# A decoder's second cross attention: normalization over two groups' turns, first sums behind the slots, first values made late

## The chip, the cores and the metric

One core of a Trainium2 chip runs the whole kernel in one launch. The metric is device time in microseconds. The kernel before took 1348.74 us (median of three runs, 1346.91 to 1352.60). Engines are named as in the profile: PE is TensorE's matmul, PEld its weight load, DVE is VectorE, ACT is ScalarE, POOL is GpSimd, SP issues DMAs.

## The reference, cut to what matters

Two decoder layers over 32 sequences of 128 tokens and 128 channels. The change lies in the second layer, in the memory stage and the differential cross attention behind it:

```
# memory (L1_attn), T = 128 tokens:   out + alpha * causal_decayed(out, W_write) @ W_read.T
x = layernorm(x + L1_attn(x))
# cross attention (L1_xattn): 16 heads, two softmaxes each, 77 keys
q, k, v = x @ Wq.T, ctx @ Wk.T, ctx @ Wv.T          # q, k: 32 heads of 4; v: 16 heads of 8
attn = softmax(q1 k1 / 2) v - lam * softmax(q2 k2 / 2) v
attn = attn * rsqrt(mean(attn^2 over the head) + eps) * subln_w * (1 - LAMBDA_INIT)
x = layernorm(x + attn @ Wp.T + bp)
x = layernorm(x + L1_ffn(x))                        # experts choose tokens: needs all of x
```

## The kernel before, in words

There is no planner: each engine has its own instruction stream, written out by hand stage by stage, and semaphores order the streams. The 32 sequences are 8 groups (`NG`) of 4 (`GB`).

**The memory stage** (`memory_*`) runs a loop over groups. Per group PE makes values (L1273), scores (L1280) and, one group behind, outputs (L1291). DVE masks the scores (L1335), adds the outputs to x (L169), takes the layer statistics (L140, L144) and normalizes (L157) two groups behind. After the loop PE turns all eight normalized groups into the transposed layout (`turn`, L165), and ACT copies them to `x_T`. Ahead of the loop the stage makes the first group's keys and values of the cross attention: `x1_tensor(early)` makes `k`, `V0`, `V1`, `V4` (V0 and V4 share PSUM bank 2), DVE copies the values away under a mask (`values_of`), and PE waits for these copies and for the combined weight `wc` (L1327) before the loop begins.

**The cross attention** (`x1_*`) runs turns, `w = -1` to `A_LAST - 1`, with `G, i = divmod(w, 4)`. In turn `w` PE works in four slots. A slot makes scores by query for sequence `w + 1` (`by_query`, two head groups `n`, each in two parts; a part 1 releases DVE's maximum, `peaks`, L986; three PSUM banks go round, so part 0 waits for the maximum three units earlier) and, between them, scores by key for sequence `w` (`by_key`, L896 and L893), of which ACT takes exponentials (`exponentials`, L1097 and L1101). Scores by key of slots 2 and 3 need the banks that ACT empties in slots 0 and 1. `values(w-1, att, summing)` multiplies the exponentials by the values (`summing` 0) or adds them up (`summing` 1), for the softmax halves `att` 0 and 1. `turn_peaks` turns the next sequence's maxima (split in three by POOL, L1176 to L1182) and ACT copies them (`peaks_in`, L1125): one copy per turn.

Between slot 3 and the last values each turn has two miscellaneous jobs (`misc_of`), which share banks 2 and 3 with the scores by key. They are the projections of coming groups (`q`, `k`, `V0`, `V1`, `V4`) and the end of past groups: ACT's `squares` (L1110, L1111), `rms` on PE (L849), DVE's `square_sum` (L1014), ACT's logarithm and exponential for the inverse root (L1073, L1075), DVE's `scaled_context` (L1021), `out` on PE (L853), `add_up` on DVE (L169, L140, L144), POOL's `layer_rstd` (L149, L151), DVE's `normalize` (L157), and `renew` (L165, copied by ACT at L1088), after which SP writes the group out. Logarithm and exponential stand together at the end of ACT's turn `i = 2`:

```
if job[0] == "rms":      # last in ACT's turn: Ln, then Exp, each with its table load
    misc(*job)
```

DVE waits for that exponential in slot 0 of the next turn. The last group ends in turns behind the last sequence, and the choice of tokens (`select_*`, L1893) starts when its `renew` is copied.

Of the kernel before, what the change touches and what calls it, by code (L numbers as in the profile page):

```python
# [20 lines left out]
def build(nc, D, out):  # L21
# [10 lines left out]
    with ExitStack() as ctx:  # L32
# [742 lines left out]
        A_LAST = NB + 6  # L775
# [51 lines left out]
        def x1_tensor(e, early=False):  # L827
# [122 lines left out]
            if early:  # L950
                for what in ("k", "V0", "V1", "V4"):
                    misc(-1, what, 0)
                return
            misc(-1, "q", 0)
            e.wait_ge(A.init, AB.init + 3)
            for w in range(-1, A_LAST):
# [7 lines left out]
                if valued:  # L964
                    values(w - 1, 0, 0)
                    values(w - 1, 0, 1)
# [5 lines left out]
                if valued:  # L972
                    values(w - 1, 1, 0)
# [5 lines left out]
        def x1_vector(e, early=False):  # L979
# [51 lines left out]
            if early:  # L1031
# [7 lines left out]
                for what in ("V0", "V1", "V4"):  # L1039
                    values_of(what, 0)  # L1040
# [25 lines left out]
        def x1_scalar(e, early=False):  # L1066
            def misc(what, G):
                src = ps[:, bank_of(what, G), :]
                if what not in ("q", "k", "rms", "renew"):
                    return  # L1070
                if what == "rms":
                    e.wait_ge(emptied(what, G), empties(what, G) + 1)
                    e.activation(a_rr[:, :], a_rr[:, :], ACT.Ln).then_inc(A.rms, 1)  # L1073
                    e.wait_ge(A.rms, AB.rms + 2 * G + 1)
                    e.activation(a_rr[:, :], a_rr[:, :], ACT.Exp, scale=-0.5).then_inc(A.rms, 1)  # L1075
# [11 lines left out]
                else:  # L1087
                    e.copy(x_T[:, group(G), :], bank4(bank_of(what, G))).then_inc(emptied(what, G), 1)  # L1088

# [140 lines left out]
        def x1_sync(e):  # L1230
            for G in range(NG):
# [3 lines left out]
                e.wait_ge(normed, NORMED["x1"] + G + 1)  # L1235
                e.dma_start(tokens_of(rows_d, G), x_tok[:, group(G), :]).then_inc(A.rows_out, 16)
                e.dma_start(tokens_of(sums_d, G), x_tok[:, group(G), :]).then_inc(A.sums_out, 16)
# [22 lines left out]
        def memory_tensor(e):  # L1260
            e.matmul(ps[:, 7, 0:P], W("w_write"), W("w_read"), start=True, stop=True).then_inc(Y.wc_full, 1)
            x1_tensor(e, early=True)
            for what in ("V1", "V4"):
                e.wait_ge(emptied(what, 0), empties(what, 0) + 1)
            e.wait_ge(Y.wc, YB.wc + 1)
            e.wait_ge(setup, EDGE)
            for G in range(NG + 1):
# [15 lines left out]
                if G >= 1:  # L1283
# [10 lines left out]
            for g in range(NG):  # L1294
                e.wait_ge(normed, NORMED["mem"] + g + 1)
                if g >= 2:
                    e.wait_ge(xT_free, RENEWED["mem"] + g - 1)
                turn(e, 6 + g % 2, x_tile(g)).then_inc(xT_full, 1)

        def memory_scalar(e):  # L1300
# [7 lines left out]
            for G in range(NG):  # L1308
                s = G % 2
                e.wait_ge(Y.v_full, YB.v_full + G + 1)  # L1310
                if G >= 2:
                    e.wait_ge(Y.out, YB.out + G - 1)
                e.copy(vC[:, s, :, :], bank4(s)).then_inc(Y.v, 1)
            for g in range(NG):
                e.wait_ge(xT_full, RENEWED["mem"] + g + 1)
                e.copy(x_T[:, group(g), :], bank4(6 + g % 2)).then_inc(xT_free, 1)

        def memory_vector(e):
# [4 lines left out]
            x1_vector(e, early=True)  # L1323
# [5 lines left out]
            for G in range(NG + 2):  # L1329
# [1029 lines left out]
```

## Time and profile before

| | us |
|---|---|
| median of three runs | 1348.74 (1346.91 to 1352.60) |
| the profiled execution | 1354.03 |
| its span, first to last instruction | 1352.2 |
| granted clock of TensorE, mean | 0.835 |
| PE, PEld, DVE, ACT, POOL busy over the span | 1012.1, 809.1, 752.6, 577.5, 616.8 |

The busy times are sums over stages with different limits, so the table names no bound. The memory stage stands from 726 to 774 us, the cross attention from 774 to 1126.6 us of the span, the choice of tokens and its experts behind it. A granted clock of 1.00 is 2.4 GHz, 0.50 is 1.2 GHz, and a value between is a stretch with both. "Idle before <- X" in a row is the time that the engine stood still before the instruction, and what ended it.

### The profile page before, as it was taken

What the parts mean: (1) busy time and instruction counts of PE and PEld (TensorE: products, weight loads), DVE (VectorE), ACT (ScalarE), POOL (GpSimd) and SP (SyncE); (2) the same over time, 40 slices, a digit from 0 to 9 for tenths busy, and PEclk for the clock granted to TensorE, in tenths of its full rate; (3) what the DMA queues carried; (4) which work ended last, traced back from release to release, by engine and by line L of the source; (5) the groups of instructions that cost most, each with busy time, mean ns of one, the idle gap of its engine ahead of it and who ended that gap; (6) DMA issues with size and microseconds to landing.
All of it is one profiled execution on the core that took longest, in us unless ns stands there. A gap on an engine that the chain in (4) does not pass through costs nothing. (4 is left out here: it accounts for less than half of the span.)

```text
span 1352.2 us, 32803 instructions
## 1 busy us (share of the span) xinstructions
PE 1012.1 (75%) x12748; PEld 809.1 (60%) x12748; DVE 752.6 (56%) x2060; ACT 577.5 (43%) x1141; POOL 616.8 (46%) x809
## 2 busy tenths in 40 slices
PE   8966788888666479999945799999999974118730
PEld 4443566665555279999934677777787753115420
DVE  3666678888687933333354834555555533752215
ACT  2334445555221067777756224555545450005410
POOL 0003455656442347777743534544555220056864
PEclk9978889999865579999975969999999996558775
DMA  9102100000001011111143000001111000002324
GB/s 390 42 1 84 48 25 25 25 25 2 2 24 39 1 32 47 47 47 50 44 131 137 23 2 3 23 21 40 40 41 40 19 18 16 1 6 41 42 32 130
DMA packets 42359, 61.01 MB, mean 45 GB/s; under 512 B 5329, under 2 KB 34516, under 8 KB 40800
## 3 DMA queue, kind: packets, MB, share of 16 engines
q1 hardware_dynamic: 31968, 45.78, 9.8%
q0 software_dynamic: 10240, 13.12, 4.6%
q8 instruction: 105, 1.72, 0.5%
q14 instruction: 46, 0.38, 0.1%
HBM read 44.21 MB, written 15.20 MB: 44 GB/s over the span
## 5 line engine op out<-in xcount | busy, mean ns | idle before, releaser
L986 DVE TENSOR_REDUCE x_peak<-ps 128x4 f32<-128x308 f32 x256 | 110.6, 474 | 123.6 <-PE ps L872 123.6
L697 POOL TENSOR_TENSOR x_d<-x_r,x_m 128x648 f32<-128x648 f32 x64 | 105.5, 1649 | 88.7 <-DVE x_m L560 87.6
L870 PE MATMUL ps<-x_kB,x_qT 32*128 32x256 f32 x512 | 133.3, 445 | 3.7 <-DVE x_peak L986 1.0
L896 PE MATMUL ps<-x_qT,x_kB 32*128 32x128 f32 (+1 forms) x1280 | 128.2, 317 | 6.1 <-ACT x_pT L1101 6.1
L149 POOL TENSOR_SCALAR veps<-mv 128x4 f32<-128x4 f32 x64 | 17.3, 270 | 224.9 <-DVE mv L144 224.8
L1729 DVE TENSOR_TENSOR tile_h<-tile_g,ps 128x512 f32<-128x512 f32 x72 | 49.5, 688 | 118.8 <-PE ps L1675 118.8
L1097 ACT ACTIVATE x_pT<-ps 128x512 f32<-128x512 f32 x128 | 76.3, 596 | 88.2 <-PE ps L893 87.7
L896 PEld LDWEIGHTS ps<-x_qT,x_kB 32*128 32x128 f32 (+1 forms) x1280 | 98.1, 188 | 9.4 <-ACT x_pT L1101 8.8
L648 ACT ACTIVATE x_pT<-ps 128x768 f32<-128x768 f32 x64 | 51.9, 811 | 104.1 <-PE ps L494 104.0
L1756 POOL DMA_INDIRECT moe_y<-tile_y,rt_dst x72 | 73.1, 1015 | 45.3 <-issue 30.6
L870 PEld LDWEIGHTS ps<-x_kB,x_qT 32*128 32x128 f32 x512 | 64.4, 194 | 32.6 <-issue 14.2
L1742 POOL DMA_INDIRECT tile_x<-moe_rows,rt_src x72 | 70.5, 979 | 27.4 <-issue 20.7
L494 PE MATMUL ps<-mats_sb,x_d 128*128 128x128 f32 x384 | 57.8, 289 | 31.5 <-POOL x_d L697 21.6
L872 PEld LDWEIGHTS ps<-x_kB,x_qT 32*128 32x128 f32 x512 | 77.6, 197 | 1.7
L1669 PE MATMUL ps<-tile_xT,tile_w 128*128 128x128 f32 x576 | 77.2, 277 | 1.1 <-ACT tile_xT L1697 1.1
L1675 PE MATMUL ps<-tile_xT,tile_w 128*128 128x128 f32 x576 | 76.9, 277 | 0.0
L1688 PE MATMUL ps<-expert_w,tile_h 128*128 x576 | 76.3, 275 | 0.0
L893 PE MATMUL ps<-x_mT,x_less 32*128 32x128 bf16 (+1 forms) x640 | 74.7, 220 | 0.0
L872 PE MATMUL ps<-x_kB,x_qT 32*128 32x52 f32 x512 | 74.0, 256 | 0.0
L1669 PEld LDWEIGHTS ps<-tile_xT,tile_w 128*128 128x128 f32 x576 | 70.9, 194 | 1.8 <-ACT tile_xT L1697 1.8
L494 PEld LDWEIGHTS ps<-mats_sb,x_d 128*128 128x128 f32 x384 | 42.6, 145 | 47.8 <-POOL x_d L697 40.8
L1675 PEld LDWEIGHTS ps<-tile_xT,tile_w 128*128 128x128 f32 x576 | 71.0, 194 | 0.0
(356 smaller groups left out, 2701.1 us busy)
## 6 DMA issues: line engine op xcount, KB each, us to landing
x_ctx<-ctx_win SPq DMA_DIRECT2D x8, 768.0 KB, 4.2
x_ctx<-ctx_rep SPq DMA_DIRECT2D x8, 720.0 KB, 4.9
moe_y<-moe_y SPq DMA_DIRECT2D x16, 256.0 KB, 3.5
expert_w<-w_T SPq DMA_DIRECT2D x3, 1024.0 KB, 9.6
x_T_sb<-x_T SPq DMA_DIRECT2D x2, 1024.0 KB, 7.8
x_tok_sb<-x_tok SPq DMA_DIRECT2D x1, 2048.0 KB, 14.2
expert_w<-gate_T SPq DMA_DIRECT2D x1, 2048.0 KB, 20.6
expert_w<-up_T SPq DMA_DIRECT2D x1, 2048.0 KB, 24.7
```

What stands on the lines that cost most here:

```text
L494: ins = e.transpose(ps[:, 4 + n, T * S:(T + 1) * S], c_d[:, u % 2, T, 4 * n:4 * n + 4, :].rearrange("p j k -> p (j k)"), ident)
L697: e.tensor_tensor(c_d[:, u % 2, :, :, 0:WIN], windows(u), c_m[:, u % 2, :].unsqueeze(1).unsqueeze(3).broadcast_to([P, 3, 8, WIN]), ALU.sub ...
L870: e.matmul(to[:, :, 0:64].rearrange("p j (t k) -> p j t k", t=2), q_g, first, start=True, stop=True)
L872: e.matmul(to[:, :, 64:SK], q_g, rest, start=True, stop=True).then_inc(A.nat_full, 1)
L893: ins = e.matmul(ps[0:rows_T, 2 + g, at * S:(at + 1) * S], keys_of(a_less, g, T), a_mT[32 * g:32 * g + 32, b % 2, :], start=False, stop=True)
L896: e.matmul(ps[0:rows_T, 2 + g, at * S:(at + 1) * S], keys_of(a_kB[:, G % 2, i, :], g, T), a_qT[32 * g:32 * g + 32, G % 2, i * S:(i + 1) * ...
L986: e.tensor_reduce(a_peak[:, b % 2, g, 4 * att:4 * att + 4], ps[:, QUERY_BANKS[u % 3], 0:4 * SK].rearrange("p (j k) -> p j k", j=4), AX.X, ...
L1097: ins = e.activation(a_pT[:, b % 2, gs, T:T + 2, :], ps[:, 2 + 2 * pair:4 + 2 * pair, 0:2 * S].rearrange("p g (t q) -> p g t q", t=2), ACT ...
L1669: ins = e.matmul(ps[:, bg, k * P:(k + 1) * P], tile_w[:, j % 2, 0, k * P:(k + 1) * P], xgT[:, j % NX, :], start=True, stop=True)
L1675: ins = e.matmul(ps[:, bg + 1, k * P:(k + 1) * P], tile_w[:, j % 2, 1, k * P:(k + 1) * P], xgT[:, j % NX, :], start=True, stop=True)
L1688: ins = e.matmul(ps[:, 4 + t % 2, 0:C], hT[:, t % 2, k * P:(k + 1) * P], chunk(down_f, k, at[t]), start=k == 0, stop=k == KC - 1)
L1756: e.indirect_dma_start(out=moe_y, out_offset=bass.IndirectOffsetOnAxis(ap=dst_i[:, t:t + 1], axis=0), in_=yS[:, t % NX, :], in_offset=None ...
```

## The change

- The jobs move: `out` from turn `(G+1, 3)` to `(G+2, 1)`, `normalize` and `layer_rstd` from `(G+2, 0)` to `(G+2, 2)`, `renew` from `(G+2, 1)` to `(G+2, 3)`. Two turns are added at the end.
- On ACT the logarithm goes to the end of the jobs of `(G+1, 3)`, ahead of `peaks_in`, and the exponential of the inverse root into turn `(G+2, 0)`, behind the softmax exponentials of slot 1. On DVE `scaled_context` goes to the end of slot 3 of that turn.
- `values(w-1, 0, 1)`, the first sums, goes from between slots 1 and 2 to behind the jobs.
- In slots 1 and 3 the first head group's part 1 goes ahead of the second head group's part 0.
- SP waits for a normalized group two rounds later, so that the loads of later context groups stand ahead of that wait.
- In the memory stage only the keys are made ahead of the loop. `V0`, `V1`, `V4` of the first group follow the loop's last output on PE; DVE copies them after its last normalization. The turns back to `x_T` go into the loop, three groups behind, on PE and ACT; the last three stand behind `V4` on PE.

```diff
-        A_LAST = NB + 6
+        A_LAST = NB + 8
@@ misc_of
-            jobs = ((("q", G + 1), ("V4", G)), (("V0", G + 1), ("renew", G - 2)),
-                    (("rms", G - 1), ("V1", G + 1)), (("out", G - 1), ("k", G + 2)))[i]
+            jobs = ((("q", G + 1), ("V4", G)), (("V0", G + 1), ("out", G - 2)),
+                    (("rms", G - 1), ("V1", G + 1)), (("renew", G - 2), ("k", G + 2)))[i]
@@ slot
-                if asked:
+                if asked and s % 2:
+                    by_query(w + 1, s, 0, 1)
+                    by_query(w + 1, s, 1, 0)
+                elif asked:
                     by_query(w + 1, s, 1, 0)
                     by_query(w + 1, s, 0, 1)
@@ x1_tensor, the turn
                 if valued:
                     values(w - 1, 0, 0)
-                    values(w - 1, 0, 1)
                 slot(w, 2)
                 slot(w, 3)
                 for job in misc_of(w):
                     if job:
                         misc(w, *job)
                 if valued:
+                    values(w - 1, 0, 1)
                     values(w - 1, 1, 0)
@@ x1_vector, the turn
-                    if s == 0 and i == 3 and 0 <= G - 1 < NG:
-                        scaled_context(G - 1)
-                if i == 0 and 0 <= G - 2 < NG:
+                    if s == 3 and i == 0 and 0 <= G - 2 < NG:
+                        scaled_context(G - 2)
+                if i == 2 and 0 <= G - 2 < NG:
                     normalize(e, LN_AT["x1"] + G - 2, G - 2, x_tile(G - 2), x_tile(G - 2)).then_inc(normed, 1)
@@ x1_scalar, the turn
-                if 0 <= w < NB:
-                    for s in range(4):
+                for s in range(4):
+                    if 0 <= w < NB:
                         exponentials(w, s)
-                jobs = [job for job in misc_of(w) if job]
-                for job in jobs:
-                    if job[0] != "rms":
+                    if s == 1 and i == 0 and 0 <= G - 2 < NG:
+                        inverse_root(G - 2)
+                for job in misc_of(w):
+                    if job:
                         misc(*job)
+                if i == 3 and 0 <= G - 1 < NG:
+                    log_of_squares(G - 1)
                 if w + 1 < NB:
                     peaks_in(w + 1)
                 if 0 <= w - 1 < NB:
                     sums(w - 1)
                 if i == 1 and 0 <= G - 1 < NG:
                     squares(G - 1)
-                for job in jobs:
-                    if job[0] == "rms":
-                        misc(*job)
@@ x1_gpsimd
-                if i == 0 and 0 <= G - 2 < NG:
+                if i == 2 and 0 <= G - 2 < NG:
                     layer_rstd(e, LN_AT["x1"] + G - 2, G - 2)
@@ x1_sync
-            for G in range(NG):
+            for G in range(NG + 2):
...
-                e.wait_ge(normed, NORMED["x1"] + G + 1)
+                if G >= 2:
+                    done = G - 2
+                    e.wait_ge(normed, NORMED["x1"] + done + 1)
...
@@ memory_tensor
-            x1_tensor(e, early=True)
-            for what in ("V1", "V4"):
-                e.wait_ge(emptied(what, 0), empties(what, 0) + 1)
+            x1_tensor(e, early=("k",))
+            e.wait_ge(emptied("k", 0), empties("k", 0) + 1)
...
+                if G == NG:
+                    x1_tensor(e, early=("V0", "V1", "V4"))
+                if G >= 3:
+                    turn_back(G - 3)
@@ memory_vector, behind its loop
+            x1_vector(e, early="values")
```

`log_of_squares` and `inverse_root` are the two halves of the former `rms` branch on ACT, each with its wait; `turn_back` is the former last loop of `memory_tensor`, and ACT's copies to `x_T` go into its loop three groups behind.

## Rows read from the trace of the kernel before

**Rows 1.** Windows on turns: length, busy of PE, PEld, DVE, ACT, POOL, PEclk, DMA.
```profile
854.55:866.96 12.41, 11.56 (x212) 9.29 (x206) 6.18 (x17) 7.59 (x14) 2.14 (x7) 0.86 0.00 1
935.34:946.15 10.81, 9.96 (x212) 8.06 (x207) 5.84 (x15) 7.60 (x14) 2.14 (x7) 1.00 0.01 2
986.55:996.00 9.45, 9.33 (x211) 7.57 (x205) 6.18 (x21) 4.17 (x9) 7.34 (x14) 1.00 0.03 7
996.00:1005.07 9.07, 8.95 (x213) 7.71 (x208) 5.00 (x12) 4.17 (x9) 5.30 (x13) 1.00 0.45 139
786.40:808.53 22.13, 21.82 (x283) 18.08 (x287) 7.61 (x17) 6.89 (x15) 8.35 (x19) 0.59 0.01 2
```

**Rows 2.** Waits in the cross attention, 775 to 1115: us, times, longest.
```profile
DVE x_cN L1021 <- ACT x_rr L1075: 16.6, 7, 3.3
PEld ps L870 <- DVE x_peak L986: 13.9, 33, 0.8
PEld ps L896 <- ACT x_pT L1101: 8.8, 7, 2.2
PE ps L946 <- POOL x_parts L1182: 3.5, 9, 0.7
```

**Rows 3.** Timeline of one turn with i = 3, ACT and PE: start, length, instruction.
```profile
936.41 1.28 ACT L1073 ACT_TABLE_LOAD   x1
937.71 0.63 ACT L1073 ACTIVATE x_rr<-x_rr 128x512 f32<-128x512 f32 x1
938.36 1.28 ACT L1075 ACT_TABLE_LOAD   x1
941.09 0.30 PEld L896 LDWEIGHTS ps<-x_qT,x_kB 32*128 32x128 f32 x4 [1.10 <-ACT x_pT L1101]
```

**Rows 4.** Timeline: values, jobs behind slot 3, the next turn's start, a renew.
```profile
938.25 0.86 PE L935 MATMUL ps<-x_pT,x_V 128*32 128x128 f32 x24
943.57 1.16 PE L853 MATMUL ps<-proj_sb,x_cN 128*128 128x128 f32 x8
945.29 0.42 ACT L1085 COPY x_kT<-ps 128x308 f32<-128x308 f32 x1 [1.08 <-PE ps L836]
946.69 0.48 PE L870 MATMUL ps<-x_kB,x_qT 32*128 32x256 f32 x1
1082.24 0.66 PE L165 MATMUL ps<-mats_sb,x_tok_sb 128*128 128x128 f32 x4
```

**Rows 5.** Timeline of the last turns and of the last group's end.
```profile
1099.47 0.30 PEld L896 LDWEIGHTS ps<-x_qT,x_kB 32*128 32x128 f32 x4 [2.15 <-ACT x_pT L1101]
1109.34 0.37 ACT L1118 COPY x_L<-ps 128x256 f32<-128x256 f32 x1 [3.63 <-PE ps L935]
1114.42 0.63 ACT L1073 ACTIVATE x_rr<-x_rr 128x512 f32<-128x512 f32 x1 [0.70 <-DVE x_rr L1014]
1117.92 2.05 PE L853 MATMUL ps<-proj_sb,x_cN 128*128 128x128 f32 x8 [4.26 <-DVE x_cN L1021]
1125.95 0.59 ACT L1088 COPY x_T_sb<-ps 128x512 f32<-128x512 f32 x1 [8.96 <-PE ps L165]
```

**Rows 6.** Timeline of the memory stage.
```profile
731.79 0.40 ACT L1307 ACTIVATE mem_exp<-mats_sb,mem_scalars 128x128 f32<-128x128 f32 x1
733.93 1.91 PE L845 MATMUL ps<-proj_sb,x_ctx 128*104 128x128 f32 x8
738.46 1.13 PE L1273 MATMUL ps<-mem_wc,x_T_sb 128*128 128x128 f32 x8 [2.62 <-DVE mem_wc L1327]
744.82 0.69 DVE L169 SCALAR_TENSOR_TENSOR x_tok_sb<-x_tok_sb,ps 128x512 f32<-128x512 f32 x1 [0.20 <-PE ps L1291]
771.49 1.11 DVE L157 TENSOR_SCALAR x_tok_sb<-x_tok_sb,mv,rstd 128x128 f32<-128x128 f32 x4 [0.47 <-POOL rstd L151]
773.35 0.59 ACT L1316 COPY x_T_sb<-ps 128x512 f32<-128x512 f32 x1 [1.00 <-PE ps L165]
```

**Rows 7.** Window at the start of the memory loop, columns as in rows 1.
```profile
738.00:742.00 4.00, 3.54 (x21) 3.57 (x22) 0.83 (x2) 0.59 (x1) 0.00 (x0) 0.69 0.13 49
```

More of the change, by code:

```diff
@@ L825, in empties, with x1_tensor @@
             return AB.free2 + USE2[what, g] if (what, g) in USE2 else AB.free3 + USE3[what, g]
-        def x1_tensor(e, early=False):
+        def x1_tensor(e, early=None):
             def misc(w, what, g):
@@ L950, in x1_tensor @@
             if early:
-                for what in ("k", "V0", "V1", "V4"):
+                for what in early:
                     misc(-1, what, 0)
@@ L977, in x1_tensor, with x1_vector @@
                     values(w - 1, 1, 1)
-        def x1_vector(e, early=False):
+        def x1_vector(e, early=None):
             def peaks(b, s, n):
@@ L1029, in add_up @@
                 layer_stats(e, LN_AT["x1"] + G, G, x_tile(G))
-            if early:
+            if early == "values":
+                for what in ("V0", "V1", "V4"):
+                    values_of(what, 0)
+                return
+            if early == "scalars":
                 chain = Link(e, A.init, AB.init + 3)
@@ L1038, in x1_vector @@
                     chain(e.tensor_reduce(lw[:, 8 + a:9 + a], lw[:, 4 * a:4 * a + 4], AX.X, ALU.add))
-                for what in ("V0", "V1", "V4"):
-                    values_of(what, 0)
                 e.wait_ge(A.lam, AB.lam + 1)
@@ L1068, in misc @@
                 src = ps[:, bank_of(what, G), :]
[L1069 to L1075, printed above, removed]
+                if what not in ("q", "k", "renew"):
                     return
@@ L1088, in misc, with log_of_squares, inverse_root @@
                     e.copy(x_T[:, group(G), :], bank4(bank_of(what, G))).then_inc(emptied(what, G), 1)
+            def log_of_squares(G):
+                e.wait_ge(emptied("rms", G), empties("rms", G) + 1)
+                e.activation(a_rr[:, :], a_rr[:, :], ACT.Ln).then_inc(A.rms, 1)
+            def inverse_root(G):
+                e.wait_ge(A.rms, AB.rms + 2 * G + 1)
+                e.activation(a_rr[:, :], a_rr[:, :], ACT.Exp, scale=-0.5).then_inc(A.rms, 1)
             def exponentials(b, s):
@@ L1234, in x1_sync @@
                     e.dma_start(ctx_r[:, G % 2, :, :], D["ctx_rep"][:, group(G + 2), :]).then_inc(ctx_in[G % 2], 16)
-                e.wait_ge(normed, NORMED["x1"] + G + 1)
-                e.dma_start(tokens_of(rows_d, G), x_tok[:, group(G), :]).then_inc(A.rows_out, 16)
-                e.dma_start(tokens_of(sums_d, G), x_tok[:, group(G), :]).then_inc(A.sums_out, 16)
+                if G >= 2:
+                    done = G - 2
+                    e.wait_ge(normed, NORMED["x1"] + done + 1)
+                    e.dma_start(tokens_of(rows_d, done), x_tok[:, group(done), :]).then_inc(A.rows_out, 16)
+                    e.dma_start(tokens_of(sums_d, done), x_tok[:, group(done), :]).then_inc(A.sums_out, 16)
         def x1_left(e):
@@ L1261, in memory_tensor, with turn_back @@
             e.matmul(ps[:, 7, 0:P], W("w_write"), W("w_read"), start=True, stop=True).then_inc(Y.wc_full, 1)
-            x1_tensor(e, early=True)
-            for what in ("V1", "V4"):
-                e.wait_ge(emptied(what, 0), empties(what, 0) + 1)
+            x1_tensor(e, early=("k",))
+            e.wait_ge(emptied("k", 0), empties("k", 0) + 1)
             e.wait_ge(Y.wc, YB.wc + 1)
             e.wait_ge(setup, EDGE)
-            for G in range(NG + 1):
+            def turn_back(g):
+                e.wait_ge(normed, NORMED["mem"] + g + 1)
+                if g >= 2:
+                    e.wait_ge(xT_free, RENEWED["mem"] + g - 1)
+                turn(e, 6 + g % 2, x_tile(g)).then_inc(xT_full, 1)
+            for G in range(NG + 3):
                 if G < NG:
@@ L1282, in memory_tensor @@
                     ins.then_inc(Y.s_full, 1)
-                if G >= 1:
+                if 1 <= G <= NG:
                     g = G - 1
@@ L1293, in memory_tensor @@
                     ins.then_inc(Y.out, 1)
[L1294 to L1298, printed above, removed]
+                if G == NG:
+                    x1_tensor(e, early=("V0", "V1", "V4"))
+                if G >= 3:
+                    turn_back(G - 3)
         def memory_scalar(e):
@@ L1307, in memory_scalar @@
             e.activation(mT0[:, :], diffs, ACT.Exp, scale=m_sm[:, 3:4]).then_inc(Y.act, 1)
[L1308 to L1316, printed above, removed]
+            for G in range(NG + 3):
+                if G < NG:
+                    s = G % 2
+                    e.wait_ge(Y.v_full, YB.v_full + G + 1)
+                    if G >= 2:
+                        e.wait_ge(Y.out, YB.out + G - 1)
+                    e.copy(vC[:, s, :, :], bank4(s)).then_inc(Y.v, 1)
+                if G >= 3:
+                    g = G - 3
+                    e.wait_ge(xT_full, RENEWED["mem"] + g + 1)
+                    e.copy(x_T[:, group(g), :], bank4(6 + g % 2)).then_inc(xT_free, 1)
         def memory_vector(e):
@@ L1322, in memory_vector @@
             chain(e.reciprocal(m_sm[:, 2:3], m_sm[:, 1:2]))
-            x1_vector(e, early=True)
+            x1_vector(e, early="scalars")
             e.wait_ge(Y.act, YB.act + 4)
```

## The prediction

> **What bounds the kernel now.** I read the table of 40 slices first, for the stages; then windows with a turn each; then the waits of the cross attention; then timelines of one turn and of both ends. The windows [rows 1] show PE busy all through a turn of the cross attention: 8.95 of 9.07 us with i = 1, 9.33 of 9.45 with i = 0. So PE's own order of work sets a turn, and the reader is to see where a turn is longer than its work. Those with i = 3 are: turn 7 takes 12.41 us at a granted clock of 0.86 (turns 11, 19 and 23 read the same), turn 15 takes 10.81 at 1.00 (turn 27 takes about as long). Between 12.41 and 10.81 lies a stretch at 1.2 GHz, a dip, which costs 1.60.
>
> The waits [rows 2] name the rest: PE stood 8.8 us in seven turns for exponentials (L1101), while DVE stood 16.6 us for the inverse root. The timeline [rows 3] has the cause in turn 15: at the end of the turn before, ACT begins a table load, the logarithm, a second load and the exponential, back to back from 936.41 on; the softmax exponentials queue behind them, and PE waits 1.10 us for the bank. The dips are in turns with this wait and in none without it, so I take it as their cause, though two of the six had the wait and no dip.
>
> **The change part by part.** The sum is made against the profiled execution, 1354.03 us (its span of 1352.2 and 1.8 around it). It lies 5.3 above the median of 1348.74, and I carry the difference over to the median.
>
> *The inverse root in two halves.* The wait goes in all seven turns: −8.8 [rows 2]. The four dips go with it: 4 × 1.60 = −6.4 [rows 1]. What is late next: the logarithm now stands ahead of ACT's copy of the maxima. From the end of slot 3 (where `out` starts, 943.57) PE had 3.12 us to the next slot 0 (946.69) [rows 4]. Renew is 0.5 shorter than `out` (0.66 against 1.16), and the first sums add about 0.65 (a values call of 0.86, overlapped), so the next slot 0 is due at 946.85. The keys' copy ended at 945.71; 0.5 earlier now, 945.2. Load 1.28, logarithm 0.63 and gaps [rows 3] end at 947.1; the copy of the maxima then ends near 947.4: PE waits 0.5 in the turn with i = 0, where the second load and the inverse root follow too. I take the load and the root as covered: the softmax exponentials of slots 0 and 1 have until slots 2 and 3, some 3 us on, to empty the banks. Six such turns: +3.0. If the cover fails, each pays 1.28 + 0.63 = 1.9 instead: +11.4.
>
> In rows 3 the logarithm begins 0.02 us behind the end of its load. The Trainium skill ("ScalarE: Activation LUTs", What ACT_TABLE_LOAD costs) gives a switch to another set 1283 ns for the load and some 1380 ns for a drain on top. The first part agrees with 1.28; the second does not show. By the page the six loads on the way would cost up to 6 × 1.38 = 8.3 more and the sum would be near 1345; the row decides.
>
> *Jobs that change turns.* `out` and renew swap between i = 1 and i = 3: PE's total in the loop is the same. On DVE the normalization (1.11 us, last but one of [rows 6]) joins `square_sum` and a values copy in i = 2; the additions join i = 1. Nothing waits for these before the next turn's scores by key, which start some 4 us behind slot 3, and in its fullest turn DVE was busy for 6.18 of 9.45 us [rows 1]: 0, and if that cover were gone 1.1 a turn, 8 in all. POOL loses 1.3 us in its fullest turn (7.34 of 9.45 [rows 1]): no price. SP's context loads stand earlier in its queue; the list of waits names none for them: 0.
>
> *First sums behind the slots.* In turns with one short job PE waited for POOL's split of the maxima, 3.5 us over nine turns [rows 2]; the sums now fill this. −2.0, bounds −3.5 and 0. No instruction is added. Against it: slots 2 and 3 come 0.65 sooner behind slots 0 and 1, so DVE and ACT have that much less time to empty banks. With 5.00 and 4.17 of 9.07 us busy [rows 1] both have it to give.
>
> *Order in odd slots.* PE waits 13.9 us in 33 turns for DVE's maximum [rows 2]. The wait ends with a reduction of another bank, which this edit does not start earlier; only two products of 52 columns come out of the way behind it. −0.5; the bounds are 0 and −3 (about 0.1 of each 0.42 wait).
>
> *The last turns.* Out(6) leaves the way of the last sequences, renew(5) joins it: −2.0 + 0.5, so the last sums (1109.34 before) come 1.5 earlier, beside the wait already counted. But group 6 now ends in the tail, and group 7's steps stand behind its steps: on DVE `square_sum` behind group 6's normalization, on ACT group 7's load and logarithm behind renew(6). From out to the end of renew's copy takes 8.62 us (1117.92 to 1126.54) [rows 5]. Group 6's starts about when the last sums are in; a load of 1.28 follows that was hidden before. So the logarithm begins about 9.9 us behind the last sums instead of 5.08 (1109.34 to 1114.42). +4.8 − 1.5 = +3.3; bounds +2 and +5.
>
> *The memory stage.* The loop's first product, at 738.46, waited for V1's and V4's copies. Now it needs the combined weight: the exponential ends at 732.19, two short DVE operations follow, so about 733.0: 5.4 earlier [rows 6]. But PE comes from idleness, at 1.2 GHz, whereas before it had 0.69 at this place [rows 7]: I give back up to 1.7. From 744.82 on DVE sets the pace (26.7 us from the first addition to the last normalization), and the turns back fit beside it. The end grows: after the last normalization (772.60) one turn and a copy took 1.34 us (to 773.94). Now there follow DVE's copy of V0 (0.7), V4, which waits for V0's bank (1.91 at the low clock [rows 6], about 1 at the full one), and turns and copies 5 and 7 in series (twice 0.66 + 0.59 and gaps): 4.4 to 6.2, so +3.1 to +4.9. Between −2.6 and +1.0: I take −0.5.
>
> Sum: −8.8 − 6.4 + 3.0 − 2.0 − 0.5 + 3.3 − 0.5 = −11.9. Against the profiled execution 1342.1, against the median 1336.8: I predict 1337.
>
> **The rivals.**
>
> *A, the load comes back.* The load and the root on ACT are not covered in turns with i = 0. For it: ACT's lag of 0.5 enters the turn already. Against it: the banks of slots 2 and 3 are wanted some 3 us later. The drain that the Trainium skill ("ScalarE: Activation LUTs", What ACT_TABLE_LOAD costs) adds would act in the same place; with 0.02 us between load and logarithm in rows 3, no chance rests on it. 6 × (1.9 − 0.5) = 8.4 dearer: 1345.
>
> *B, the dips stay.* They follow from something else in the turn than the 1.1 us wait. For it: two of the turns with the wait had no dip. Against it: no turn without the wait had one. 6.4 given back: 1343.
>
> *C, slower: new dips.* With the first sums gone from between slots 1 and 2, half a turn is small-tile scores with less of the 128-row values between them; the granted clock falls there. For it: in turns 0 and 1 PE was busy 21.82 of 22.13 us and the mean clock was 0.59 [rows 1]: a busy PE alone doesn't hold the full clock. Against it: one of the two values calls stays in its place. From 8 dips on (11.9 / 1.60) the gain is gone; with one in every second turn, 16, it comes to 1337 + 25.6 = 1362.
>
> *D, the start is warm.* With PE busier at the end of the memory stage, the low clock at the start of the cross attention ends sooner: two turns in 22.13 us instead of 2 × 9.07, 4.0 less. With the memory term at −2.6 and the order at −3: 1337 − 4.0 − 2.1 − 2.5 = 1328. Against it: PE stands still longer there than before, while V4 waits for V0.
>
> **How the numbers follow.** The forecast has 0.58 (its own range 1331 to 1343), A 0.16, B 0.06, C 0.08, D 0.12. A difference under 0.5%, 6.7 us, can't be told from none here. Faster: most of the forecast, 0.55, D's 0.12 and 0.02 of B; slower: C's 0.08; the same: A's 0.16, B's other 0.04 and the forecast's upper end, 0.03. The range runs from 1323 (D with the tail at +2 and no wait at the head of turns with i = 0, 1324) to 1350 (A and B together with the tail at +5 come to 1353); C lies outside.
>
> **What would show it.** Turns with i = 3 near 9.3 us at a clock of 1.00, and DVE's wait for the inverse root and PE's for L1101 gone. Turns with i = 0 near 9.95, with a wait of about 0.5 for the copy of the maxima (L1125 of before), and no second wait in their slots 2 and 3 (that would be A). PE's first product of the memory loop near 733, its last copy to `x_T` 4.4 to 6.2 us behind the last normalization. In the tail some 10 us from the last sums to the logarithm. Wrong is the forecast if turns with i = 3 keep their length, if clocks under 1.00 show in other turns, or if the time is outside 1331 to 1343.

## The result and the profile after

The changed kernel took 1329.28 us (median of four runs, 1323.65 to 1330.98) against 1349.50 for the kernel before beside it (four runs, 1346.91 to 1352.60): ratio 0.9859, 95% interval 0.9823 to 0.9896. That is 20.2 us less where 11.9 were forecast. The profiled execution took 1328.18 us with a span of 1326.4.

Windows of the profile after, from one copy of the maxima to the next, columns as in [rows 1]: turns 7, 15 (i = 3), 16 (i = 0) and 17 (i = 1), turns 0 and 1 together, and turns 2 to 30 in one row.

```profile
846.91:855.90 8.99, 8.92 (x219) 7.62 (x211) 3.82 (x10) 5.82 (x12) 3.09 (x9) 1.00 0.01 2
921.64:931.02 9.38, 9.31 (x223) 8.01 (x214) 3.82 (x10) 6.33 (x13) 3.49 (x9) 1.00 0.11 31
931.02:940.19 9.17, 9.10 (x187) 7.70 (x190) 5.77 (x13) 5.81 (x12) 5.68 (x12) 1.00 0.09 15
940.19:949.70 9.51, 9.44 (x218) 8.63 (x213) 5.92 (x16) 3.58 (x9) 6.18 (x14) 1.00 0.18 68
781.49:802.52 21.03, 21.03 (x283) 17.93 (x287) 7.70 (x17) 6.90 (x15) 8.94 (x20) 0.61 0.01 2
802.52:1068.75 266.23, 264.07 (x5843) 230.44 (x5838) 154.36 (x408) 139.79 (x287) 135.89 (x294) 1.00 0.09 27
```

The same stretch, turns 2 to 30, in the profile before:

```profile
808.53:1093.73 285.20, 274.25 (x5847) 224.33 (x5842) 157.12 (x408) 141.52 (x289) 133.40 (x295) 0.98 0.09 27
```

Turn 15 went from 10.81 to 9.38, turn 7 from 12.41 to 8.99, and no turn from 2 to 30 shows a clock below 1.00. Turns 2 to 30 lost 18.97 us. PE's idle time fell by 8.8 of them (285.20 less 274.25 before, 266.23 less 264.07 now); the other 10.2 are busy time. The four dips' 6.4 are among them, since the same work is busy for longer at a low clock; the other 3.8 are not taken apart here.

Waits of the cross attention in the profile after, which answer to [rows 2]:

```profile
DVE x_cN L1024 <- ACT x_rr L1095: 7.1, 2, 5.7
PEld ps L870 <- DVE x_peak L989: 6.5, 30, 0.7
```

PE's wait for the exponentials (L1101 of before, L1108 now) has no row for L896 any more; the 2.5 us that are left there are put down to issue alone. DVE's wait for the root is left only in the tail. ACT at the end of turn 15 and PE at the head of the next, the places of [rows 3, 4]:

```profile
928.23 0.59 ACT L1087 COPY x_T_sb<-ps 128x512 f32<-128x512 f32 x1
928.75 0.42 ACT L1084 COPY x_kT<-ps 128x308 f32<-128x308 f32 x1
929.18 1.28 ACT L1091 ACT_TABLE_LOAD   x1
930.48 0.63 ACT L1091 ACTIVATE x_rr<-x_rr 128x512 f32<-128x512 f32 x1
931.02 0.25 ACT L1132 CAST x_mT<-ps 128x128 bf16<-128x128 f32 x1
930.81 0.69 PE L870 MATMUL ps<-x_kB,x_qT 32*128 32x256 f32 x2
931.41 0.38 PE L896 MATMUL ps<-x_qT,x_kB 32*128 32x128 f32 x2
933.64 0.86 PE L938 MATMUL ps<-x_pT,x_V 128*32 128x128 f32 x24
```

The keys' copy, load, logarithm and copy of the maxima stand back to back, so PE's scores by key start 0.60 behind its scores by query. Slots 0 and 1 take 2.83 us (930.81 to 933.64). In the turn before they took 2.36.

The tail (answers to [rows 5]) and the end of the memory stage (to [rows 6]):

```profile
1080.57 0.37 ACT L1125 COPY x_L<-ps 128x256 f32<-128x256 f32 x1 [1.69 <-PE ps L938]
1086.23 0.68 DVE L1017 TENSOR_TENSOR x_rr<-ps,x_e 128x512 f32<-128x512 f32 x1
1088.12 0.59 ACT L1087 COPY x_T_sb<-ps 128x512 f32<-128x512 f32 x1 [4.47 <-PE ps L165]
1088.72 1.28 ACT L1091 ACT_TABLE_LOAD   x1
1090.02 0.63 ACT L1091 ACTIVATE x_rr<-x_rr 128x512 f32<-128x512 f32 x1
1101.55 0.59 ACT L1087 COPY x_T_sb<-ps 128x512 f32<-128x512 f32 x1 [8.96 <-PE ps L165]
...
732.04 2.04 PE L1288 MATMUL ps<-mem_wc,x_T_sb 128*128 128x128 f32 x8 [5.10 <-issue]
738.96 0.69 DVE L169 SCALAR_TENSOR_TENSOR x_tok_sb<-x_tok_sb,ps 128x512 f32<-128x512 f32 x1 [0.20 <-PE ps L1306]
765.61 1.11 DVE L157 TENSOR_SCALAR x_tok_sb<-x_tok_sb,mv,rstd 128x128 f32<-128x128 f32 x4 [0.47 <-POOL rstd L151]
767.38 2.04 PE L845 MATMUL ps<-proj_sb,x_ctx 128*104 128x128 f32 x8 [5.08 <-DVE x_V L1003]
770.31 1.99 ACT L1332 COPY x_T_sb<-ps 128x512 f32<-128x512 f32 x3 [10.27 <-PE ps L165]
```

Where the time went, by stage, profile against profile (25.8 us of span): turns 2 to 30 −18.97; last copy of the maxima to the end of the tail +0.58; memory stage −0.75; the way from the memory stage into turn 0 −3.3 and turns 0 and 1 −1.1; stages that the change does not touch −2.3. The profiled execution before lay 4.5 above the median of 1349.50 and the one after 1.1 below its own. Loop, tail and memory stage together make −19.1, which is the difference of the medians within 1.1; the rest is read as a difference between executions, on which experiment 11 has more.

### The profile page after: what moved, and what is told of

Read it like the earlier page. It is cut to its first block and busy times, and to the rows that moved or that the text cites. A ratio compares the mean times of both kernels' runs of the same rounds, so it can differ in the third digit from the quotient of the medians.

```text
span 1326.4 us, 32802 instructions
## 1 busy us (share of the span) xinstructions
PE 993.1 (75%) x12748; PEld 810.5 (61%) x12748; DVE 749.5 (57%) x2060; ACT 576.3 (43%) x1141; POOL 620.1 (47%) x809
## 5 line engine op out<-in xcount | busy, mean ns | idle before, releaser
L896 PE MATMUL ps<-x_qT,x_kB 32*128 32x128 f32 (+1 forms) x1280 | 125.3, 316 | 0.1
L896 PEld LDWEIGHTS ps<-x_qT,x_kB 32*128 32x128 f32 (+1 forms) x1280 | 96.8, 187 | 2.5 <-issue 2.5
L1705 PEld LDWEIGHTS ps<-expert_w,tile_h 128*128 128x128 f32 x576 | 70.1, 192 | 0.3 <-issue 0.2
```

The source lines that it names most:

```text
L896: e.matmul(ps[0:rows_T, 2 + g, at * S:(at + 1) * S], keys_of(a_kB[:, G % 2, i, :], g, T), a_qT[32 * g:32 * g + 32, G % 2, i * S:(i + 1) * ...
L1705: ins = e.matmul(ps[:, 4 + t % 2, 0:C], hT[:, t % 2, k * P:(k + 1) * P], chunk(down_f, k, at[t]), start=k == 0, stop=k == KC - 1)
```

## The experiments

Experiments 1 to 4 ran on one chip, 5 to 8 on a second and 9 to 11 on a third, each time beside the kernel before; each ratio is against that. Each kernel has one profile, of one execution; medians and ratios are over all executions. The question after the result was why the gain exceeded the forecast's terms. So the parts were run singly, then together, then the one in doubt was undone.

**1. The spread alone.** Sums, order and memory stage as before.

```diff
-            jobs = (..., (("V0", G + 1), ("renew", G - 2)), ..., (("out", G - 1), ("k", G + 2)))[i]
+            jobs = (..., (("V0", G + 1), ("out", G - 2)), ..., (("renew", G - 2), ("k", G + 2)))[i]
...  # and log_of_squares at the end of i = 3, inverse_root in i = 0,
...  # scaled context, normalization, row writes and the two more turns as in the whole diff
```

> The kernel before with the normalization spread over two groups' turns alone (the jobs' turns, logarithm and inverse root apart, the later context, normalization and row writes); sums, order in odd slots and memory stage as before. Theory S (the wait for the inverse root is the main cost, and the dips of the clock hang on it): turns with i = 3 fall to about 9.4 us at a clock of 1.00, turns with i = 0 grow by about 0.45, the tail by about 0.6; together 13 to 15 us less than before (about 1335.5). Rival R (the dips have another cause, and part of the gain needs the moved sums as cover): the dips stay in turns 7, 11, 19 and 23, which then take about 11 us, and the gain is 6 to 8 us (about 1342).

Measured: 1340.75 us, ratio 0.9953 (0.9929 to 0.9976). Windows of turn 15 and of turns 2 to 30, and the wait for the split:

```profile
929.61:939.64 10.03, 9.71 (x224) 7.54 (x214) 4.01 (x11) 6.33 (x12) 3.23 (x9) 1.00 0.19 53
806.50:1082.52 276.02, 265.83 (x5843) 216.76 (x5838) 155.95 (x408) 139.79 (x287) 135.67 (x295) 1.00 0.09 26
```
```profile
PE ps L946 <- POOL x_parts L1184: 5.2, 14, 0.7
```

The stall and all dips are gone, as theory S has it, but turns with i = 3 stop at 10.03 instead of 9.4 and the gain is 6.3 us (0.47% of 1347.67, by the ratio), R's size. The short renewal now stands ahead of the turn of the maxima, and PE waits for POOL's split there: 14 such waits, where before had nine. Two turns with i = 1 (13 and 21) also took 10.5 and 10.8 us through waits that the profile puts down to issue alone, 2.3 us that no other kernel here shows; their cause stays open.

**2. The memory part alone.**

```diff
-            for G in range(NG + 1):
+            for G in range(NG + 3):
...  # turns back inside the loop, V0, V1, V4 at G == NG
```

> The kernel before with the later values of group 0 and the woven turns back in the memory stage alone. Theory S: the stage itself ends about 0.7 us earlier, and since PE works without a pause from V4 through the last turns back, the low clock at the start of the cross attention starts and ends some 6 us earlier: turns 0 and 1 and the turn before them take about 4 us less; together 4 to 5.5 us less than before (about 1344.5). Rival R (the early end of the low clock in the changed kernel came from the cross attention's own edits, or is chance): turns 0 and 1 stay near 22.1 us and the turn ahead of them near 12.4; the whole is 0 to 1.5 us less (about 1348.5).

Measured: 1349.80 us, ratio 1.0006 (0.9984 to 1.0029): nothing that can be measured, rival R. Its turns 0 and 1 took 20.95 us, but so did those of experiment 1 (21.01), which has the memory stage of before. Its loop is that of before, and had three dips (turns 11, 19 and 23) where the profile before has four: how many come is not fixed by the loop's code.

**3. The first sums alone.**

```diff
                     values(w - 1, 0, 0)
-                    values(w - 1, 0, 1)
                 slot(w, 2)
...
+                    values(w - 1, 0, 1)
                     values(w - 1, 1, 0)
```

> The kernel before with the first sums moved behind the slots alone (order in odd slots as before). Theory S: it shortens only turns with one short job behind the slots or none (2, 3, 5, 28, 29, 30), by some 0.5 us each: 2 to 4 us less (about 1346), and the turns with i = 3 keep their wait for the exponentials and their dips. Rival R (slots 2 and 3, now 0.65 us sooner behind slots 0 and 1, wait longer for ACT's exponentials or DVE's maxima): the long turns grow by 0.1 to 0.6 us each and the time is the same or up to 5 us longer.

Measured: 1353.33 us, ratio 1.0048 (1.0023 to 1.0073): slower. Turn 15, turns 2 to 30, and the wait for the exponentials (8.8 before [rows 2]):

```profile
923.67:936.74 13.07, 11.56 (x212) 9.23 (x206) 6.51 (x20) 7.59 (x13) 2.98 (x8) 0.87 0.01 2
797.11:1084.69 287.58, 275.69 (x5848) 226.05 (x5842) 157.12 (x408) 141.37 (x289) 133.28 (x295) 0.96 0.09 27
```
```profile
PEld ps L896 <- ACT x_pT L1101: 13.4, 7, 2.8
```

Both theories had half of it. The short turns (2, 3, 5, 28 to 30) lost 4.1 us together. But without the sums between slots 1 and 2 PE comes 0.65 us sooner to the banks that ACT has not yet emptied: turns 7, 11, 19 and 23 went from 12.41 to between 13.02 and 13.07, and 15 and 27, which had no dip, now have one. At 1.60 each these two dips are 3.2 us, more than the 2.4 that turns 2 to 30 lost: without them the longer stalls and the shorter short turns would about cancel. The profiled execution (1345.67) is the fastest of the twelve, so the profile shows less than the 5.7 us that the medians lie apart.

**4. The order in odd slots alone.**

```diff
+                if asked and s % 2:
+                    by_query(w + 1, s, 0, 1)
+                    by_query(w + 1, s, 1, 0)
+                elif asked:
```

> The kernel before with the other order of the products by query in odd slots alone. Theory S: PE's wait for DVE's maxima in the list of waits falls from 13.9 us in 33 waits to about half, but slots 2 and 3 keep their 2.20 us in a turn, since the maximum of the other bank ends last all the same: 0 to 1 us less (about 1348.5). Rival R (the wait is what sets the odd slots): 0.1 to 0.2 us less in each of 31 turns, 3 to 6 us less (about 1344.5).

Measured: 1348.13 us, ratio 0.9993 (0.9969 to 1.0017). The wait for DVE's maxima nearly vanished (13.9 us in 33 waits before [rows 2], half of that forecast by S) and the time stayed, as S expected:

```profile
PEld ps L870 <- DVE x_peak L989: 1.8, 7, 0.8
```

Not quite nothing came of it: turns 2, 3, 5 and 30 were 0.25 us shorter each in the profile, too little for the times to show.

**5. Spread and sums together.** The two diffs of experiments 1 and 3 and nothing else.

> The kernel before with the spread normalization and the first sums behind the slots together; order in odd slots and memory stage as before. Theory I (the two edits need each other: the sums alone made turns with i = 3 longer by 0.65 us and cost 6 us, the spread alone left them at 10.03 us, since PE then waits about 0.4 us for POOL's split behind the short job and 0.75 for the copy of the maxima): turns with i = 3 fall to 9.4 us, short turns (2, 3, 5, 28 to 30) to 8.6 and less, no dips; about 17 us less than before (about 1331). Rival A (the edits add up as measured singly, and the rest of the gain comes from the order or the memory stage): about the same as before (1347).

Measured: 1327.40 us, ratio 0.9837 (0.9797 to 0.9878): the whole gain. Turn 15, turns 0 and 1, turns 2 to 30, and the wait for the maxima:

```profile
922.09:931.46 9.37, 9.25 (x223) 7.51 (x214) 3.87 (x10) 6.33 (x12) 3.23 (x9) 1.00 0.12 37
785.24:802.87 17.63, 16.51 (x284) 14.18 (x287) 7.60 (x17) 7.00 (x16) 8.59 (x19) 0.84 0.01 2
802.87:1069.44 266.57, 262.98 (x5844) 217.03 (x5838) 155.86 (x408) 139.78 (x288) 136.15 (x295) 1.00 0.09 27
```
```profile
PEld ps L870 <- DVE x_peak L986: 20.2, 63, 0.7
```

Theory I holds. For turns 2 to 30 the four corners are 285.20 (before), 276.02 (spread), 287.58 (sums), 266.57 (both). The spread takes 9.2 without the sums and 21.0 with them; the sums add 2.4 without the spread and take 9.5 with it (7.1 if the 2.3 of experiment 1's two odd turns are left out). The 11.8 us by which the pair beats the sum of the two come, turn by turn, from four places: the 0.65 that the sums alone add to a stall (3.4 in all), the 0.66 for which PE waits behind the short renewal in turns with i = 3 of the spread alone (4.0), the two dips more of experiment 3 (3.2) and the two odd turns of experiment 1 (2.3), less 1.1 that the sums gain less in the short turns once the spread is there. The first two are the mechanism; the dips and the odd turns need not come in each execution. And the order edit took the wait for the maxima from 20.2 to 6.5 us between this kernel and the changed one, while the stretch went from 266.57 to 266.23. The reading is that PE still had products of other head groups to finish while PEld waited; the lengths show only that the wait cost 0.3 us.

**6. All but the memory part.** The changed kernel with the memory stage of before (the diff of experiment 2, undone).

> The changed kernel with the memory stage of before (spread, sums and order stay). Theory I: the memory part is worth 0 to 1.5 us, the order in odd slots 0 to 1, so this is within 2 us of the changed kernel (about 1330) and within 1 of the kernel with spread and sums alone; turns 0 and 1 are as long as there, since the length of the low clock at the start of the cross attention changes from kernel to kernel without this edit too. Rival M (with the denser end of the memory stage the low clock at the start of the cross attention ends sooner): 3 to 5 us slower than the changed kernel (about 1333.5), and all of that before turn 2.

Measured: 1329.39 us, ratio 0.9835 (0.9805 to 0.9865), as theory I has it; turns 0 and 1 took 20.63 us, no longer than with the memory part (21.03). Rival M falls. In experiments 3 and 5, with the same memory stage, these turns took even 17.62 and 17.63 us, so their length changes without the memory part; what sets it stays open.

**7. The halves together again.**

```diff
-                    if s == 1 and i == 0 and 0 <= G - 2 < NG:
-                        inverse_root(G - 2)
...
                     sums(w - 1)
+                if i == 3 and 0 <= G - 1 < NG:
+                    log_of_squares(G - 1)
+                    inverse_root(G - 1)
...  # and the logarithm's old place ahead of peaks_in goes
```

> The changed kernel with the inverse root put back directly behind the logarithm, both behind the copies of the maxima and the sums at the end of turns with i = 3. Theory S (the stall for the softmax exponentials comes from two loads and two functions back to back, and the dips of the clock from that stall): PE waits 1 to 1.7 us in slots 2 and 3 of turns with i = 0, the wait of 0.49 at their head goes, and dips to 1.2 GHz come back in those turns, most of six: 10 to 16 us slower than the changed kernel (about 1342). Rival R (the dips came from the old turns of the jobs): the stall comes back, no dips do: 4 to 7 us slower (about 1335). Rival N (the jobs' new turns alone removed the stall, the halves need not be apart): 0 to 3 us faster, since the wait at the head goes.

Measured: 1349.96 us, ratio 1.0007 (0.9974 to 1.0041): the gain is gone, 20 us. Windows of turns 15, 16 and 20:

```profile
921.93:930.56 8.63, 8.56 (x207) 7.46 (x201) 3.81 (x10) 4.51 (x10) 2.74 (x8) 1.00 0.10 30
930.56:941.95 11.39, 9.96 (x212) 8.26 (x207) 5.78 (x13) 7.79 (x14) 6.44 (x13) 1.00 0.07 13
969.55:984.14 14.59, 13.16 (x213) 10.49 (x207) 5.90 (x13) 7.78 (x14) 8.98 (x16) 0.77 0.10 20
```
```profile
PEld ps L896 <- ACT x_pT L1108: 10.6, 6, 1.8
```

Theory S, and dearer than it said. The stall is back, now in turns with i = 0 (11.39 where no dip came, 9.17 in the changed kernel), and five of the six have low clock: 3.4 us of it in turns 8 and 12, 6.8 in 20, 24 and 28. So the dips moved with the stall into turns that had none, with every job in its new turn, and rivals R and N fall.

**8. Renewal's copy on DVE, and the normalization behind the other work in i = 2.**

```diff
+                    if job and job[0] == "renew":
+                        e.wait_ge(filled(*job), fills(*job) + 1)
+                        e.tensor_copy(x_T[:, group(job[1]), :], bank4(bank_of(*job))).then_inc(...)
+                if i == 2 and 0 <= G - 2 < NG:
+                    normalize(e, LN_AT["x1"] + G - 2, ...)
...  # ACT's copy for renew and the normalization's old place, ahead of the jobs, go
```

> The changed kernel with the renewal's copy to x_T on DVE instead of ACT, and DVE's normalization behind square_sum and the values copy in turns with i = 2. Theory H (at the end of turns with i = 3 ACT works without a pause through renewal's copy 0.59, keys' copy 0.42, load 1.28, logarithm 0.63, and this chain sets the copy of the maxima): the chain ends 0.5 to 0.6 us earlier and the wait of 0.49 at the head of turns with i = 0 goes in six turns, 2.9 us; in the tail the logarithm of group 7 comes 1.7 us earlier from the order on DVE and up to 1.3 more because the load does not stand behind the copy; together 4 to 6 us faster than the changed kernel (about 1325). Rival P (the split of the maxima on POOL, or PE's own work, ends last at that place): 0 to 0.2 us a turn, and 1.5 to 3 in the tail: about 1327.5. Rival V (the copy on DVE delays the first maxima of the next turn): turns with i = 0 grow by up to 0.6 us, the time is the same as the changed kernel's.

Measured: 1324.61 us, ratio 0.9804 (0.9773 to 0.9836). ACT at the end of turn 15, and in the tail:

```profile
930.00 0.60 ACT L1105 ACTIVATE x_pT<-ps 128x512 f32<-128x512 f32 x1 [0.64 <-PE ps L893]
931.22 0.41 ACT L1087 COPY x_kT<-ps 128x308 f32<-128x308 f32 x1 [0.62 <-PE ps L836]
931.65 1.28 ACT L1092 ACT_TABLE_LOAD   x1
...
1085.22 1.28 ACT L1092 ACT_TABLE_LOAD   x1
1087.21 0.63 ACT L1092 ACTIVATE x_rr<-x_rr 128x512 f32<-128x512 f32 x1 [0.70 <-DVE x_rr L1017]
```

Theory H was wrong on the loop: the turns kept their lengths (9.37 and 9.18), but for turn 27 (8.35 instead of 9.03). With renewal's copy gone ACT waits 0.62 us for PE's product of the keys, and the keys' copy starts 1.22 behind the exponential, as it did with the copy in between. In the tail H was right: the load no longer stands behind the copy and runs while the logarithm's input is made, and from the last copy of the maxima to the end of the last copy to `x_T` took 29.1 us instead of 33.4 (4.3 less).

**9. The logarithm ahead of the keys' copy**, on top of experiment 8.

```diff
+                if i == 3 and 0 <= G - 1 < NG:
+                    log_of_squares(G - 1)
                 for job in misc_of(w):
                     if job:
                         misc(*job)
-                if i == 3 and 0 <= G - 1 < NG:
-                    log_of_squares(G - 1)
```

> The kernel with renewal's copy on DVE, and besides the logarithm (with its load) ahead of the keys' copy on ACT in turns with i = 3. Theory K (the copy of the maxima is late because ACT waits for PE's product of the keys, and only then copies the keys 0.41, loads 1.28 and takes the logarithm 0.63; moving renewal's copy could not help, since that ended before the keys' product): the load and the logarithm now run while PE multiplies, the copy of the maxima follows PE's turn of the maxima at once, slots 0 and 1 of turns with i = 0 go from 2.84 back to 2.35 us, six times 0.49: 2.9 us faster than with renewal's copy alone (about 1321.7). Rival L (the second load, ahead of the softmax exponentials of turns with i = 0, still ends last): slots 2 and 3 of these turns grow by what slots 0 and 1 lose; the same time (about 1324.6).

Measured: 1321.51 us, ratio 0.9798 (0.9760 to 0.9836), 3.1 below experiment 8 by medians, though the intervals overlap. Windows of turns 15 and 16:

```profile
923.91:932.55 8.64, 8.57 (x209) 7.47 (x203) 4.71 (x12) 5.69 (x12) 1.79 (x6) 1.00 0.22 64
932.55:941.99 9.44, 9.37 (x211) 8.05 (x204) 5.76 (x13) 5.87 (x13) 7.41 (x14) 1.00 0.09 14
```

Theory K, in turns 15 and 16 as in three more such pairs: the two turns together took 18.08 instead of 18.55, slots 0 and 1 were back at 2.36, and slots 2 and 3 kept 2.21. The 0.49 at the head was this chain on ACT.

**10. Another order at the end of the memory stage**, on top of experiment 9.

```diff
+                if G == NG + 1:
+                    x1_vector(e, early=("V0",))          # ahead of the last normalization
...
-                    x1_tensor(e, early=("V0", "V1", "V4"))
+                    x1_tensor(e, early=("V0", "V1"))
...
+                if G == NG + 1:
+                    x1_tensor(e, early=("V4",))          # behind turn_back(6)
```

> The kernel of the row above and besides another order at the end of the memory stage: DVE copies group 0's V0 ahead of the last normalization, in its wait for POOL's root, and PE turns groups 5 and 6 back ahead of V4 and group 7 behind it. Theory E (5 us of idleness of PE ahead of V4, for DVE's copies of V0 and V1 behind the last normalization, set the end of the stage): the last copy to x_T comes 2 to 2.5 us behind the last normalization instead of 5.6, the stage is 3 us shorter, and the whole 3 us faster than the row above (about 1318.7). Rival W (the clock takes it back: PE starts the cross attention with a longer stretch at 1.2 GHz, as turns 0 and 1 show): the whole is the same as the row above within 1.5 us.

Measured: 1320.54 us, ratio 0.9798 (0.9755 to 0.9841). The last normalization, the last copy to `x_T`, and the window of turns 0 and 1:

```profile
760.42 1.11 DVE L157 TENSOR_SCALAR x_tok_sb<-x_tok_sb,mv,rstd 128x128 f32<-128x128 f32 x4
762.77 0.59 ACT L1335 COPY x_T_sb<-ps 128x512 f32<-128x512 f32 x1 [1.53 <-PE ps L165]
```
```profile
774.71:798.90 24.19, 24.19 (x282) 20.63 (x286) 7.79 (x17) 6.90 (x15) 11.16 (x23) 0.50 0.01 2
```

The mechanism of E worked: the copy ends 1.83 us behind the normalization (763.36 less 761.53) instead of 6.0 in experiment 9, and the stage is 4.1 us shorter. The time is the same within 1.5 us, which is rival W: turns 0 and 1 took 24.19 us, at 1.2 GHz throughout, instead of 21.04, so 3.15 of the 4.1 went back to the clock. That the earlier start is what lengthened them is argued and not shown: there is one profile of each, and these turns took from 17.6 to 22.1 us in kernels whose memory stage is that of before.

**11. The changed kernel once more.**

> The changed kernel itself, once more, for its time on the same chip and a second profile. If the early end of the low clock at the start of its cross attention (turns 0 and 1 in 21.03 us, the turn ahead of them in 9.14) belongs to the change, it is there again; if it is chance, these lengths differ by up to 4 us between the two profiles. The time is within 2 us of 1329, and turns 2 to 30 are the same within 0.1 us each.

Measured: 1330.12 us, ratio 0.9871 (0.9836 to 0.9905). Turns 0 and 1, and turns 2 to 30:

```profile
783.09:804.12 21.03, 21.03 (x284) 17.91 (x287) 7.69 (x17) 6.89 (x16) 8.92 (x20) 0.61 0.01 2
804.12:1070.33 266.21, 264.07 (x5843) 230.47 (x5838) 154.20 (x408) 139.63 (x287) 135.52 (x294) 1.00 0.09 27
```

The loop repeats within 0.02 us, and turns 0 and 1 are the same. The way from the last copy to `x_T` to the first copy of the maxima, 9.2 us in the first profile, took 11.3 here (12.5 before). So of the 3.3 us on that way 2.1 differ between executions of one kernel. The other 1.1, and the 1.1 of turns 0 and 1, came in experiment 1 (10.9 and 21.0 us) and in experiment 4 (11.3 and 20.8) as well, which share no edit, so nothing there is seen to belong to one part of the change.

## Why the prediction was right, and where it was not

The direction and the place were right, and 1329.3 lies in the range of 1323 to 1350. It lies 1.7 below the likeliest case's own range, which the prediction named as a sign of being wrong: the main mechanism held, the sum of the terms was too small. Loop, tail and memory stage made −19.1 where −11.9 stood. The 7.2 between them came from the stall (2.9), the short turns (1.7, sums and order together), the tail (1.0), the exchange of `out` and renew (0.8, priced at nothing), the head of turns with i = 0 (0.5) and the memory stage (0.3).

- *The inverse root in two halves*, −8.8. Right in mechanism (experiment 7), too small in size. The wait row on which it rested names 1.10 us in turn 15 [rows 3], the wait at the head of slot 2. Slots 2 and 3 together took 3.87 us there (939.70 to 943.57 [rows 4]) and take 2.21 now, so the stall was 1.67. Slot 2 has 1.48 of it and slot 3 the other 0.18: the row counts the time in which PEld stood still, and not that the scores by query, which otherwise run beside the scores by key, had been made alone ahead of it. Over seven turns −11.7, of which one stands in the tail. Where slots 2 and 3 begin, before and after, and what follows slot 3 now:

```profile
939.70 0.69 PE L870 MATMUL ps<-x_kB,x_qT 32*128 32x256 f32 x2
941.90 0.47 PE L870 MATMUL ps<-x_kB,x_qT 32*128 32x256 f32 x1
925.33 0.48 PE L870 MATMUL ps<-x_kB,x_qT 32*128 32x256 f32 x1
926.05 0.43 PE L870 MATMUL ps<-x_kB,x_qT 32*128 32x256 f32 x1
927.54 0.66 PE L165 MATMUL ps<-mats_sb,x_tok_sb 128*128 128x128 f32 x4
```

- *The dips*, −6.4. Right: 12.41 against 10.81 [rows 1], and none is left. Experiment 7 shows the cause that was argued: bring the stall back in other turns and they come there. Rival B falls. That the stall makes dips likely and not certain is seen (four turns of six in the loop before, three in experiment 2 with the same loop, all six in experiment 3, five in experiment 7); what decides in one turn stays open.
- *The 0.5 at the head of turns with i = 0*, +3.0. Right: 0.47 to 0.49 a turn, by the named chain (experiments 8 and 9), and 2.5 in the loop, as turns 7 and 27 have less of it. But turns with i = 0 took 9.17 us and not the 9.95 that were to show it: the late copy of the maxima ends the window of the turn ahead, which it makes 0.74 longer (9.38 against 8.64 in experiment 9), and its own turn begins late and comes out 0.27 shorter than before. Its cover held: slots 2 and 3 stayed at 2.2 us, so rival A falls. The load again took 1.28 us and the logarithm began 0.02 us behind its end (929.18 and 930.48); the drain that the Trainium skill ("ScalarE: Activation LUTs", What ACT_TABLE_LOAD costs) adds does not show after the change either.
- *First sums behind the slots*, −2.0 with bounds of −3.5 and 0. This is the step whose working failed. It was priced alone, by the waits for the split in short turns, and "both have it to give" took ACT's slack as given in every turn. Alone it costs (+2.4 in turns 2 to 30, experiment 3), because in turns with i = 3 ACT had nothing to give, and dips came with that; on top of the spread it is worth 7.1 to 9.5 (experiments 1 and 5). The forecast also let renewal change places with `out` at no price, "PE's total in the loop is the same". Without the sums behind slot 3 that short job leaves PE waiting for the split, 10.03 us instead of 9.38: they are the cover that the term of nothing rested on. The prediction did not argue this cover for the exchange; that the exchange cost so little in the changed kernel is luck in that respect. In the changed kernel the short turns lost 4.2 us, order included, where −2.0 and −0.5 stood.
- *Order in odd slots*, −0.5. Right within what can be told: experiments 4 and 5. (The 33 of the row are waits, not turns.)
- *The last turns*, +3.3. The part behind the last sums was right: 9.45 us to the logarithm instead of 5.08, +4.4 against +4.8. The part ahead of them gained 3.8 (from the last copy of the maxima to the last sums 15.6 us before, 11.8 now), about the 1.5 and the wait of 2.15 [rows 5]; but a low clock at 1101 to 1105 in the profile before went as well, and its share is not separated. The net is +0.6, or +2.3 with the seventh stall counted above.
- *The memory stage*, −0.5. Right: −0.75. (The prediction's own parts add up to between −2.3 and +1.2, not −2.6 and +1.0.) From the stage's first product to the first addition (738.96) it is 5.0 us shorter, and behind the last normalization 5.6 us instead of 1.3. Experiments 2 and 6 show no gain in time.
- *Rival C*: no turn from 2 to 30 has a clock under 1.00. *Rival D* came out near the measured time for another reason: turns 0 and 1 were 1.1 us shorter, not 4.0, and are as short or shorter without the memory part (21.0 in experiment 1, 20.6 in 6, 17.6 in 3 and 5).

Experiment 9 is the fastest version whose every step was seen to work, 25.8 us under the kernel before by medians (1321.51 against 1347.29).

## What to carry to other kernels

Price an edit in the company of the others: what a piece of work between two waits is worth depends on which of them ends last, and here moving the sums was a loss while the stall stood, and over a third of the loop's gain once it was gone. Read a stall's size from the length of the stretch (slots 2 and 3 against their normal length), not from the wait's row, and add to it what a lower clock behind it costs. And a long row in the list of waits is no price: 13.7 us of waiting for the maxima went, and 0.3 us of time.

## What the runs showed of the hardware

A stall of 1.7 to 2.3 us once in four turns of an otherwise busy PE was in most of these turns followed by a stretch of 3.4 or 6.8 us at 1.2 GHz (12.41 us at a mean of 0.86 in turn 7 before, 14.59 at 0.77 in experiment 7), which cost 1.6 to 3.2 us, about as much as the stall itself; in the profiles where PE waited only 0.5 to 0.75 us in these turns (the changed kernel, experiment 1) there was none. The end of the memory stage and the start of the cross attention ran at 1.2 GHz for 34 us without a break in experiments 9 and 11 (767.0 to 801.1 in experiment 9), and where the memory stage was 4 us shorter the stretch was longer by 3.4 (761.3 to 798.9, experiment 10). It is not always so long: the kernel before had 30.7 us (773.6 to 804.4) and experiment 5 only 13.7 (777.2 to 790.9), with the same memory stage. A table load on ACT does not wait for the input of the function behind it: in experiment 8 it ended 0.70 us before that input was there, and ACT stood idle in between.
